# Adjacency-weighted attention: GpSimd takes four and two tiles in alternate blocks, and the maxima come from the operands of the scores

## The edit

Blocks are taken in pairs. In the even block GpSimd multiplies all four tiles in one instruction; in the odd block it takes two, and VectorE takes the other two (x = 2 and 3), the first of which has its scores made a block earlier. GpSimd's instructions per pair go from four to two, and its tiles stay at six.

A unit of the maxima is now one head, 128 queries and all 2048 keys: eight products of 96 rows x 64 columns from `qst` and `kmain`, the operands of the scores, instead of twelve 32-row products of four heads and 512 keys from `qnat` and `knat`, which are gone with their loads. The 16 maxima per query are split into two float16 parts and turned by VectorE's transpose, not by TensorE, and placed by four transfers in place of two. `qst` holds four passes. The bias is added to x in the projection stage, stored to DRAM as `xb_rows`, and read from there.

```diff
+def on_vector(i, x):
+    return i % 2 == 1 and x >= 2
+def exp_place(i, x):
+    return 6 - x if i % 2 else x + 1
...
 def block_items(i, first, last):
-    return (tiles[:2] + max_t + [("max",)] + tiles[2:3] + extra_items(j, u, first, last) + tiles[3:] + [("pvd",)])
+    extra = extra_items(j, u, first, last)
+    if i % 2 == 0:
+        return (score_items(i + LB, (0, 1), last) + [("max",)] + score_items(i + LB, (2,), last) + extra
+                + score_items(i + LB, (3,), last) + score_items(i + LB + 1, (2,), last) + [("pvd",)])
+    return ([("max",)] + score_items(i + LB, (1,), last) + extra + score_items(i + LB, (0, 3), last) + [("pvd",)])
...
             def max_group(b, k, p, banks):
-                pairs = ((0, 0), (0, 1), (1, 0))
-                for i, (l, r) in enumerate(pairs):
-                    for h in range(4):
-                        rows = slice(h * HD, (h + 1) * HD)
-                        mm = nc.tensor.matmul(banks[:, h, :], qnat[rows, k % 2, l, t * P:(t + 1) * P],
-                                              knat[rows, g, r, kc * 512:(kc + 1) * 512],
-                                              start=(i == 0), stop=(i == len(pairs) - 1))
+                for kc in range(N // 512):
+                    for half in range(2):
+                        q = t * P + half * 64
+                        mm = nc.tensor.matmul(banks[half * 64:half * 64 + 64, kc, :], qst[0:KROWS, k % QB, h, q:q + 64],
+                                              kmain[0:KROWS, g, h, kc * 512:(kc + 1) * 512], start=True, stop=True)
                 mm.then_inc(max_mm, 1)
...
             def max_out(b, k, p, banks):
-                nc.vector.tensor_reduce(mpart[:, k % 2, :, t, kc], banks, AX_X, ALU.max).then_inc(max_red, 1)
+                nc.vector.tensor_reduce(m16[:, k % 2, p:p + 1], banks.rearrange("p a k -> p (a k)"),
+                                        AX_X, ALU.max).then_inc(max_red, 1)
+            def turn_maxima(b, k):
+                nc.vector.scalar_tensor_tensor(mparts[:, 0, :], m16[:, k % 2], -2.0, m16[:, k % 2], ALU.mult, ALU.add
+                                               ).then_inc(mhi, 1)
+                nc.vector.scalar_tensor_tensor(mparts[:, 1, :], m16[:, k % 2], -1.0, mparts[:, 0, :],
+                                               ALU.mult, ALU.subtract).then_inc(mlo, 1)
+                nc.vector.transpose(mrow[:, :], mparts[:, :, :].rearrange("p r n -> p (r n)")).then_inc(maxt_cp, 1)
...
             def weights_b(b, i):
-                pool.wait_ge(exp_b, 3 * V + 2)
-                nc.gpsimd.tensor_tensor(slot[:, 0:2], slot[:, 0:2],
-                                        adjT[:, c % 2, 2 * w, :].unsqueeze(1).to_broadcast([P, 2, QC]), ALU.mult
-                                        ).then_inc(mul_b, 1)
-                pool.wait_ge(exp_b, 3 * V + 3)
-                nc.gpsimd.tensor_tensor(slot[:, 2], slot[:, 2], adjT[:, c % 2, 2 * w + 1, :], ALU.mult
-                                        ).then_inc(mul_b, 1)
+                if i % 2 == 0:
+                    pool.wait_ge(exp_b, 6 * half + 4)
+                    both = slot.rearrange("p (k h) q -> p k h q", k=2)
+                    nc.gpsimd.tensor_tensor(both, both, adjT[:, c % 2, 2 * w:2 * w + 2, :].unsqueeze(2)
+                                            .to_broadcast([P, 2, 2, QC]), ALU.mult).then_inc(mul_b, 1)
+                else:
+                    pool.wait_ge(exp_b, 6 * half + 6)
+                    nc.gpsimd.tensor_tensor(slot[:, 0:2], slot[:, 0:2],
+                                            adjT[:, c % 2, 2 * w, :].unsqueeze(1).to_broadcast([P, 2, QC]), ALU.mult
+                                            ).then_inc(mul_b, 1)
```

More of the change, by code:

```diff
@@ L54 @@
 VW = HD + 1
-MAXP = QT * (N // 512)
+MAXP = 4 * QT
+QB = 4
 MAX_AT = 11
@@ L105, in has_max_t, with score_items @@
     return u == MAX_AT and not (last and j == NPASS - 1)
+def score_items(i, order, last):
+    return [] if last and i >= NBLK else [("s", i, x) for x in order]
 def block_items(i, first, last):
     j, u = divmod(i, 2 * NW)
-    tiles = [] if last and i + LB >= NBLK else [("s", i + LB, x) for x in range(4)]
-    max_t = [("max_t", j + 1)] if has_max_t(j, u, last) else []
-    return (tiles[:2] + max_t + [("max",)] + tiles[2:3] + extra_items(j, u, first, last) + tiles[3:] + [("pvd",)])
+    extra = extra_items(j, u, first, last)
[3 more added lines that the diff above has]
+    return ([("max",)] + score_items(i + LB, (1,), last) + extra + score_items(i + LB, (0, 3), last) + [("pvd",)])
 def tail_items():
@@ L120, in prologue_ring_items @@
 def prologue_ring_items():
-    return [("max_t", 0)] + [("s", i, x) for i in range(LB) for x in range(4)]
+    return score_items(0, (0, 1, 2, 3), False) + score_items(1, (2, 1, 0, 3), False)
 RING = 3
@@ L151, in ring_before @@
 def ring_before(first):
-    held = [("s", LB - 1, x) for x in range(4 - RING, 4)]
+    held = score_items(1, (1, 0, 3), False)
     if first:
@@ L182, in attention_layer @@
         kmain = sb("kmain", [SROWS, 2, 4, N], F16)
-        knat = sb("knat", [P, 2, 2, N], F16)
         vmain = sb("vmain", [P, 2, KT, 4, VW], F32)
-        qst = sb("qst", [SROWS, 2, 4, QC], F16)
-        qnat = sb("qnat", [P, 2, 2, QC], F16)
+        qst = sb("qst", [SROWS, QB, 4, QC], F16)
         pw = sb("pw", [P, RB, 4, QC], F32)
-        mpart = sb("mpart", [P, 2, 4, QT, N // 512], F32)
-        m16 = sb("m16", [P, 4 * QT], F32)
-        mrow = sb("mrow", [4 * QT, 2, P], F16)
+        m16 = sb("m16", [P, 2, 4 * QT], F32)
+        mparts = sb("mparts", [P, 2, 4 * QT], F16)
+        mrow = sb("mrow", [P, 32], F16)
         pvd_s = sb("pvd_s", [P, 2, QC], F32)
@@ L287, in consumed @@
                 i, x = k, item[2]
[L288 to L292, removed]
+                half = NBLK // 2 * b + i // 2
+                if on_vector(i, x):
+                    return mul_a, LEAD + 2 * half + x - 1
+                return exp_b, 6 * half + exp_place(i, x)
             return y_done, LEAD + (NC * b + k) * QT + item[2] + 1
@@ L297, in _ @@
         def _(sp):
-            for done in (*hi_stored, *lo_stored, *v_stored, out_done, *raw_in, *rscr_in, *rden_in):
+            for done in (*hi_stored, *lo_stored, *v_stored, *xb_stored, out_done, *raw_in, *rscr_in, *rden_in):
                 sp.sem_inc(done, LEAD)
@@ L306, in load_x, with load_k @@
                              ).then_inc(x_ready[s], 16)
[L309 to L318, removed]
+            def load_k(b, g, pair):
+                rows = bass.ds(b * D + g * P + pair * 2 * HD, 2 * HD)
+                for row, part in ((0, KHI), (1, KHI), (2, KLO)):
+                    sp.dma_start(kmain[row * HD:(row + 1) * HD, g, 2 * pair:2 * pair + 2],
+                                 parts[part, rows, :].rearrange("(h d) t -> d h t", d=HD)
+                                 ).then_inc(k_ready[g][pair], 16)
             def q_rows(b, k):
@@ L326, in load_q @@
                 for row, part in ((0, QHI), (1, QLO), (2, QHI)):
-                    sp.dma_start(qst[row * HD:(row + 1) * HD, k % 2],
+                    sp.dma_start(qst[row * HD:(row + 1) * HD, k % QB],
                                  parts[part, rows, cols].rearrange("(h d) t -> d h t", d=HD)
                                  ).then_inc(q_ready[k % 2], 16)
[L331 to L334, removed]
             def load_v(b, g, h):
@@ L350, in place_maxima @@
                 sp.wait_ge(maxt_cp, NPASS * b + j + 1)
-                for r in range(2):
-                    sp.dma_start(qst[KROWS + r:KROWS + r + 1, j % 2], mrow[:, r, :]
-                                 ).then_inc(mrow_in[j % 2], 16)
+                for i in range(4):
+                    sp.dma_start(qst[KROWS:SROWS, j % QB].rearrange("r h (t q) -> r (h t) q", t=QT)[:, :, i * 32:(i + 1) * 32],
+                                 mrow[i * 32:(i + 1) * 32, :]).then_inc(mrow_in[j % 2], 16)
             def store(b, c):
@@ L373, in project_batch @@
                     if not (last and c >= NC - 2):
-                        sp.wait_ge(xT_ps, DT * (n + 1))
+                        sp.wait_ge(xb_done, n + 1)
                         load_x(n + 2, s)
                     if last and c == 1:
-                        for r in range(2):
-                            load_kn(0, 0, r)
-                        load_qn(0, 0)
+                        load_q(0, 0)
+                        for pair in range(2):
+                            load_k(0, 0, pair)
                         load_adj(0, 0)
@@ L382, in project_batch @@
                         load_adj(0, 1)
[L383 to L386, removed]
+                        load_q(0, 1)
+                        load_k(0, 1, 0)
                     sp.wait_ge(lo_done, LEAD + 4 * (n + 1))
@@ L395, in project_batch @@
                                  ).then_inc(v_stored[s], 16)
+                    sp.wait_ge(xb_done, n + 1)
```

(121 more changed lines are left out.)

33 lines of the change are left out of this document (16 added, 17 removed).

## The computation

```python
q, k, v = (split_heads(x @ W.T) for W in (Wq, Wk, Wv))
scores = einsum('bhqd,bhkd->bhqk', q, k) / sqrt(32)
attn = softmax(scores + log(adj + 1e-6)[:, None], axis=-1)
out = einsum('bhqk,bhkd->bhqd', attn, v) @ Wo.T + bo
return layernorm(x + out)
```

## Where the time went without the edit

| what | before |
|---|---|
| median of three runs | 4334.27 us (4331.3 to 4341.21) |
| the profiled execution's own time | 4346.71 us |
| its span | 4344.9 us |
| TensorE (PE) busy | 4105.4 us, 94% |
| GpSimd (POOL) busy | 3842.9 us, 88% |
| VectorE (DVE) busy | 3686.3 us, 85% |
| ScalarE (ACT) busy | 2704.9 us, 62% |
| granted TensorE clock, mean | 0.975 of full |

### Its profile

The page is one execution under the profiler, slowest core; times in us unless marked ns, Lnnn a source line. Parts: engine busy times, 40 slices in busy tenths (PEclk is TensorE's granted clock), DMA queues, the critical chain, the costliest instruction groups (busy, mean ns, idle before and its releaser), DMA issues.

```text
span 4344.9 us, 98318 instructions
## 1 busy us (share of the span) xinstructions
PE 4105.4 (94%) x31056; PEld 1351.9 (31%) x31056; DVE 3686.3 (85%) x3587; ACT 2704.9 (62%) x4805; POOL 3842.9 (88%) x2217
## 2 busy tenths in 40 slices
PE   8987999999999999999999999999999999999996
PEld 5642223222222232222232322222322322222322
DVE  5658898888888888888888898888988888889882
ACT  3324666666666666666666666666666666666664
POOL 1005999999999999999999999999999999999997
PEclk9987999999999999999999999999999999999998
DMA  6785333543345333443336333543346333453310
GB/s 212 239 244 88 62 66 75 102 81 66 60 90 101 70 66 75 93 91 59 63 82 115 67 66 71 98 90 57 60 86 109 72 61 69 99 86 66 61 42 24
DMA packets 1442777, 378.57 MB, mean 87 GB/s; under 512 B 1275216, under 2 KB 1415632, under 8 KB 1442256
## 3 DMA queue, kind: packets, MB, share of 16 engines
q1 hardware_dynamic: 1442256, 372.09, 41.6%
HBM read 286.39 MB, written 67.63 MB: 81 GB/s over the span
## 4 chain that ended last, share of the span: by engine, by line
PE 54%; POOL 25%; issue 12%; DVE 5%; ACT 2%; SPq 1%; DMA 1%; POOLq 0%; ACTq 0%; DVEq 0%
PE ps L654 22%; POOL pw L934 15%; PE ps L591 13%; PE ps L575 10%; POOL pw L938 8%; PE ps L533 5%; DVE mpart L819 3%; PE ps L607 3%; ACT pw L718 1%; POOL attnT L946 1%; DVE adjT L813 1%; DVE pw L804 1%; PE ps L524 1%; ACT ps L713 1%; SPq L346 0%
## 5 line engine op out<-in xcount | busy, mean ns | idle before, releaser
L934 POOL TENSOR_TENSOR pw<-pw,adjT 128x1024 f32<-128x1024 f32 x1024 | 2436.4, 2379 | 427.9 <-ACT pw L718 426.5
L819 DVE TENSOR_REDUCE mpart<-ps 128x4 f32<-128x2048 f32 x1024 | 2341.8, 2287 | 342.1 <-PE ps L575 338.0
L718 ACT ACTIVATE pw<-ps 128x512 f32<-128x512 f32 x3072 | 1711.3, 596 | 1260.8 <-PE ps L591 1253.9
L654 PE MATMUL ps<-pw,vmain 128*33 128x512 f32 x8192 | 1981.0, 602 | 29.9 <-POOL pw L934 23.4
L938 POOL TENSOR_TENSOR pw<-pw,adjT 128x512 f32<-128x512 f32 x1024 | 1322.8, 1292 | 45.5 <-ACT pw L718 45.5
L591 PE MATMUL ps<-qst,kmain 98*64 98x512 f16 x8192 | 1298.1, 391 | 36.0 <-issue 19.4
L575 PE MATMUL ps<-knat,qnat 32*128 32x512 f16 x12288 | 868.3, 386 | 115.5 <-DVE mpart L819 113.9
L591 PEld LDWEIGHTS ps<-qst,kmain 98*64 98x64 f16 x8192 | 398.0, 109 | 1209.6 <-issue 760.6
L804 DVE TENSOR_TENSOR pw<-ps,adjT 128x512 f32<-128x512 f32 x1024 | 698.7, 682 | 68.3 <-ACT ps L713 54.6
L654 PEld LDWEIGHTS ps<-pw,vmain 128*33 128x33 f32 x8192 | 456.6, 112 | 928.4 <-issue 446.0
L713 ACT ACTIVATE ps<-ps 128x512 f32<-128x512 f32 x1024 | 606.8, 593 | 98.2 <-PE ps L591 98.2
(11 more groups left out here) (39 smaller groups left out, 713.3 us busy)
## 6 DMA issues: line engine op xcount, KB each, us to landing
adj_nat<-in_adj SPq DMA_DIRECT2D x2048, 64.0 KB, 2.4
qk_parts<-adjT SPq DMA_DIRECT2D x128, 256.0 KB, 2.6
qst<-qk_parts SPq DMA_DIRECT2D x192, 128.0 KB, 2.9
kmain<-qk_parts SPq DMA_DIRECT2D x48, 512.0 KB, 9.1
adjT<-in_x SPq DMA_DIRECT2D x32, 512.0 KB, 4.4
v_rows<-adjT SPq DMA_DIRECT2D x32, 512.0 KB, 3.2
knat<-qk_parts SPq DMA_DIRECT2D x32, 512.0 KB, 3.7
qnat<-qk_parts SPq DMA_DIRECT2D x128, 128.0 KB, 2.7
```

The source lines that it names most:

```text
L654: mm = nc.tensor.matmul(pvd[h * 64:h * 64 + VW, :], vmain[:, g, 2 * w + x // 2, 2 * s + h, :], pw[:, i % RB, x, :], start=(w == 0 and x < ...
L718: nc.scalar.activation(pw[:, i % RB, x, :], bank, ACT.Exp, scale=SCALE).then_inc(exp_b, 1)
L819: nc.vector.tensor_reduce(mpart[:, k % 2, :, t, kc], banks, AX_X, ALU.max).then_inc(max_red, 1)
L934: nc.gpsimd.tensor_tensor(slot[:, 0:2], slot[:, 0:2], adjT[:, c % 2, 2 * w, :].unsqueeze(1).to_broadcast([P, 2, QC]), ALU.mult).then_inc(m ...
```

## Forecast, written ahead of the run

The prediction took the maxima's single-copy banks as the bound: 3.69 us per block, plus 0.11 output product and 0.03 turn, 3.83 against 3.82; +10 us over 1024 blocks, perhaps 5 for projection stores: 4348 us, range 4262 to 4415.

## On the chip

The kernel now needs 10.1% more time.

The changed kernel takes 4774.99 us (median of four runs, 4772.79 to 4777.22) against 4337.52 us before: a ratio of 1.101, 95% interval 1.0991 to 1.1029. It is 10% slower, outside the range of the prediction.

A forecast was written before the change was run, and what follows sets the result against it.

The forecast's parts named there:

- 0.03 us per block: Attention blocks, VectorE: the prediction's whole allowance for turning the maxima there, 0.03 us per block.
- GpSimd would stop setting the pace: GpSimd's weight products: alone they would then allow about 3.6 us per block, with another loop standing close behind.
- 4.57 and 2.39: GpSimd's four-tile and two-tile instructions: 4.57 + 2.39 = 6.96 us per pair of blocks instead of 7.38.
- The loop of the maxima: Products of the maxima, VectorE's reduction and handover on four uncopied banks: from 3.47 to 3.67 us per block.
- products of 1.03 us: TensorE's new products of the maxima: 0.86 + 0.17 us of filling where 0.83 stood, 0.20 more.
- 3.69 with TensorE's small waits: Per block: the 3.67 us loop, taken as 3.69 because the order of the tiles leaves small waits.
- the 0.30 of before: Gap from the end of one reduction to the next product of the maxima, 0.30 us in the kernel before.
- the 3.83 of the sum: Forecast time per block, loop plus output product plus the maxima's turn: 3.83 us against 3.82 before.
- The sum's term for the output product: TensorE's output product, 1.13 us in four of 32 blocks, no longer hides: 0.11 us per block.
- The prediction's strongest case for a faster kernel: Loop at its floor of 3.67 us, half the output product hidden: 3.73 us per block, about 4245 us.
- slower: Whole kernel: slower by over 0.2%, chance 0.47; within 0.2% had 0.17, faster by over 0.2% had 0.36.

## Review

### Why the prediction was wrong

The prediction was 4348 us, nearly no change, and 4775 was measured.

- **The main cause is an instruction that the prediction did not price.** Once per pass of 16 blocks the changed kernel turns the maxima on VectorE: it splits the 16 maxima per query into two float16 parts and transposes them. For this the prediction added 0.03 us per block, half a microsecond per pass, and that is the step that failed: it cost 0.49 us per block (501 us over 1024 blocks). The first of its instructions reads two operands from SBUF, and lasts 5.308 us at the median instead of the 0.149 us of a one-operand instruction on the same data: it is held while GpSimd works, and GpSimd goes from one instruction to the next without a break as long as it has weights ready. With a one-operand instruction in its place (and the low half of the maxima left out) the kernel took 4274.11 us, 501 us less; with the old turn through TensorE and PSUM put back alone it took 4286.2 us. The same kind of instruction, added with no use to the kernel before, made that 375.5 us slower.
- **The hold costs more than it lasts.** VectorE also reduces the maxima and empties score banks, so while it stands TensorE stops (5.38 us in the pass looked at), and GpSimd uses up the weights that lie ready. In 59 of the 63 held passes VectorE is let in only then, with the pipeline drained. TensorE comes back mostly at 1.2 GHz (granted clock 0.62 of full over 9.1 us): three groups of products take 6.94 us instead of 3.74. In that pass 5.5 us of hold became 8.4 us of time; 501 us over 63 held passes is 8.0 each.
- **The four-tile instruction is innocent.** Split in two of two tiles the kernel took 4776.47 us, and the hold stayed, 5.7 us at the median.
- **That GpSimd would stop setting the pace was right.** Its two instructions took 4.54 and 2.36 us (4.57 and 2.39 had been forecast), and with the hold gone it idles 38 us of 500.
- **The loop of the maxima was mis-sized, on the slow side.** The four banks of the maxima have one copy, so their products, VectorE's reduction and the handing over between the two form a loop. The products of 1.03 us were right, but a loop of 3.67 us in each block, and 3.69 with TensorE's small waits, was not. In the timeline of the changed kernel the reduction that ends at 2049.68 us is followed by the next products at 2049.74, 0.06 us later and not the 0.30 of before. So the loop gives 3.45 us in one block of a pair, and TensorE's 17 streams of 0.215 us (3.66) fill the 3.67 of the other: 3.56 on average. Without the hold the attention takes 120.2 us per 32 blocks (median distance of the starts of two reductions), 3.76 per block against the 3.83 of the sum; the kernel before, taken the same way, has 123.2, or 3.85. What fills the 0.2 us per block over 3.56 was not taken apart. The sum's term for the output product does not come out of its row: 1.13 us in four of 32 blocks is 0.14 us per block, not 0.11.
- **The prediction's strongest case for a faster kernel, 4245 us,** worked with 3.73 us per block, a loop at its floor; that is about what the kernels without the hold show, 4274 and 4286. The direction turned on the price of one short instruction.
- **That "slower" had the largest chance, 0.47, is luck.** It stood on the longer loop of the maxima and the output product. Without the hold, and with that loop and that product as they are, the kernel is 1.1 to 1.3% faster than before.

### What to carry to other kernels

Before an instruction is moved to VectorE beside a busy GpSimd, count its operands in SBUF. With one of them in PSUM (258 and 278 ns), or in a form that reads a single tensor (149 ns), the instruction was not held here. With two in SBUF, an instruction that took 0.16 us while GpSimd did nothing took 5.3 us at the median beside a busy GpSimd, and 6.9 us where its like was added to the kernel before. In a profile, look for rows whose mean is far above that of the same shape on another line (5376 ns beside 175 here); such a row may be a hold and not work, although it counts as busy. When an engine that feeds others is held, add the refilling and the lower clock of an idle TensorE to the price.

### What the runs showed of the hardware

The hold was there to be read in the kernel before. Two groups by line of it, 2000 to 2500 us, both VectorE sums of two SBUF operands of one shape:

```profile
L868 DVE TENSOR_TENSOR mv<-mv 128x4 f32<-128x4 f32 x4 | 6.8, 1703 | 0.1
...
L860 DVE TENSOR_TENSOR mv<-stats 128x4 f32<-128x4 f32 x4 | 0.6, 155 | 0.0
```

L868 means 1703 ns, eleven times L860, which follows another such sum while GpSimd pauses.

The Trainium skill, "SBUF — State Buffer", section "Who interferes with whom", states the rule: "A DVE instruction with two SBUF inputs contends with a GpSimd instruction that reads SBUF". The traces agree: 5.308 us against 0.149 for one input, and 0.161 us in the one pass of the changed kernel in which GpSimd was doing nothing.

The Trainium skill, in the same page's section "Summary: rules for kernel authors", has the second of the two to issue blocked until the first finishes. Here the wait often went on: through the next GpSimd instruction in 59 of the 64 passes of the changed kernel (5.22 to 5.49 us), and through four more in the timeline of the kernel before with the instruction added, 7.23 us where no GpSimd instruction there took more than 2.37. It ended 0.02 to 0.04 us after the end of a GpSimd instruction, in these cases the last one before a pause.

That it lasts until GpSimd pauses is not a rule, though. In four passes of the changed kernel it ended after 2.56 to 3.74 us, between two GpSimd instructions that adjoin in the records, and the next instruction with two SBUF operands was then held in its turn, 2.26 to 2.27 us. And L868 of the kernel before was held 25 times of 32, each time for one GpSimd instruction alone (view of one line, and one case in the timeline):

```profile
L868 DVE TENSOR_TENSOR mv<-mv x32: 161/2210/2248, 554.4 to 4337.9; 128x4 f32<-128x4 f32 x32
```

```profile
2037.48 2.35 POOL L934 TENSOR_TENSOR pw<-pw,adjT 128x1024 f32<-128x1024 f32 x1 [0.41 <-ACT pw L718]
2037.64 2.22 DVE L868 TENSOR_TENSOR mv<-mv 128x4 f32<-128x4 f32 x1
...
2039.80 1.26 POOL L938 TENSOR_TENSOR pw<-pw,adjT 128x512 f32<-128x512 f32 x1
```

L938 follows L934 at once, with its exponentials ready since 1.8 us, and still L868 ended at 2039.86, 0.02 us after L934. What decides whether such an instruction is let in between two GpSimd instructions that adjoin stays open. GpSimd's own instructions became no longer by the hold (4.536 us).
